# Widening the first expert product of a two-layer attention and feed-forward kernel from units of 4, 2 and 2 sequences to halves of 4

### Which function is being tuned?

```python
x = x + softmax(n @ ctx.T) @ ctx                        # cross attention, context of 77 rows
# first layer's feed-forward: latent attention of 16 heads, then all 8 experts
mla  = attention(n) @ o_w + o_b
p    = softmax(mla @ router_w + router_b); top 2 of 8, made to sum to 1 -> combine
h1   = gelu(einsum('bsd,edf->ebsf', mla, w1) + b1)      # e=8 experts, 128 -> 256
h2   = einsum('ebsf,efd->ebsd', h1, w2) + b2            # 256 -> 128
x    = x + n + 0.3 * sum_e combine[e] * h2[e]
x    = x + similarity_attention(n, ctx)                 # second layer's cross attention, w_sim, W_qv
x    = x + (gelu(n @ W1[7] + b1[7]) @ W2[7] + b2[7]) * softmax(n @ Wr.T)[7]   # one expert of 512
```

### Which lines change?

The first product and the gelu go over halves of 4 sequences: `m1:1` and `gelu:1` now cover units 1 and 2 together with 512 columns, and there is no `m1:2` and no `gelu:2`. The second product and the sums stay on units of 4, 2 and 2; `m2:2,e` reads the gelus that `m2:1,e` read. These must live until unit 2 is done, so the second half's gelus have a home for all eight experts (`hT1`) in `qbd`, which is dead after the attention. The last expert's gelus, which were in `qbd`, move to `kst` (unit 0) and `w1s` (units 1 and 2). A gelu of the second half no longer waits for a second product to free its slot. The text of the order is new from its first word to its last.

```diff
-        gT = qbd[:, 0:GROUPS // 2, :, :]...rearrange("p (c t) -> p c t", c=F1)
+        hT1 = qbd[:, :, :, :]...rearrange("p (e c t) -> p e c t", e=E0, c=F0)
+        gT_first = kst[:, :, 0:BATCH * S]...rearrange("p (c t) -> p c t", c=F1)
+        gT_rest = w1s[:, :, :]...rearrange("p (c t) -> p c t", c=F1)
         def h1_bank(k, c):
-            if k % 2 == 0 or k >= 2 * E0:
+            if k % 2 == 0:
                 return c
             return (6 if k < E0 else 4) + c
         plan = stages_of("""
-            warm:8 a_q:0 warm:5 z_sel:0 p1_parts:1 ...
+            spare warm:2 z_sel:0 warm:2 a_q:0 z_msp ...
             def gelu0(u, e):
-                    if k >= 2:
+                    if u == 0 and k >= 2:
                         act.wait_ge(s["h2_ps"], k - 1)
-                    act.activation(hT[:, k % 2, c, 0:n], ps[:, h1_bank(k, c), 0:n], ACT.Gelu,
+                    act.activation(hT1[:, e, c, :] if u else hT[:, k % 2, c, :], ps[:, h1_bank(k, c), :], ACT.Gelu,
             def m1(u, e, c):
-                pe.wait_ge(s["ao2_ok"], min(u, 1) + 1)
+                pe.wait_ge(s["ao2_ok"], u + 1)
-                    pe.wait_ge(s["gelu_ok"], F0 * (k - (2 if k <= 2 * E0 else 1)) + c + 1)
+                    pe.wait_ge(s["gelu_ok"], F0 * (k - 2) + c + 1)
-                dst, x = ps[:, h1_bank(k, c), 0:n], ao2[...][:, toks(u)]
+                dst, x = ps[:, h1_bank(k, c), :], ao2[:, u, :]
+            def h_of(u, e, c, i):
+                if u == 0:
+                    return hT[:, e % 2, c, i * S:(i + 1) * S]
+                a = (UNITS[u][0] - HALF + i) * S
+                return hT1[:, e, c, a:a + S]
             def m2(u, e):
-                pe.wait_ge(s["gelu_ok"], F0 * (k + 1))
+                pe.wait_ge(s["gelu_ok"], F0 * (min(u, 1) * E0 + e + 1))
             def xT2(u):
-                pe.wait_ge(s["gelu_ok"], F0 * E0 * (u + 1))
+                pe.wait_ge(s["gelu_ok"], F0 * E0 * (min(u, 1) + 1))
```

More of the change, by code:

```diff
@@ L276, in wide, with gT @@
             return lambda n: t.unsqueeze(2).to_broadcast([t.shape[0], t.shape[1], n])
+        def gT(u, c):
+            a = (UNITS[u][0] - HALF) * S
+            return gT_rest[:, c, a:a + UNITS[u][1] * S] if u else gT_first[:, c, :]
         def h1_bank(k, c):
-            if k % 2 == 0 or k >= 2 * E0:
+            if k % 2 == 0:
                 return c
@@ L302, in build @@
[L302 to L305, removed]
@@ L322, in build @@
-            m1:2,2,1 acc:2,0 fw1 p4_ln:1 m2:2,1 p4_hq:0 p4_norm:1 m1:2,3,0 m1:2,3,1 m2:2,2 p4_hh:0 acc:2,1 m1:2,4,0 m1:2,4,1
-            gelu:2,3 acc:2,2 gelu:2,4 p4_outd:0 gelu:2,5 p4_T:1 p5_ln:0 acc:2,3 p4_out:0 m2:2,3 m1:2,5,0 acc:2,4 gelu:2,6
-            p4_simd:1 m1:2,5,1 m2:2,4 acc:2,5 p4_exp:1 gelu:2,7 p4_nbm:1 p5_norm:0 m1:2,6,0 m1:2,6,1 p4_sim:1 m2:2,5 p4_probs:1
-            p4_mx:1 m1:2,7,0 m1:2,7,1 p5_T:0 m2:2,6 acc:2,6 acc:2,7 p4_pT:1 m2:2,7 p5_router:0 p4_hh:1 p4_ln:2 p4_hq:1 p5_f1:0,0
@@ L326, in build @@
-            p4_norm:2 p5_f1:0,1 p4_outd:1 p4_out:1 p5_f1:0,2 p4_T:2 p5_ln:1 p5_f1:0,3 p4_sim:2 p4_simd:2 x2b:2 p5_norm:1 p5_exp:0
-            p4_nbm:2 p5_f2:0,0 p4_mx:2 p4_exp:2 p4_probs:2 p5_f2:0,1 p5_prob:0 p4_pT:2 p5_T:1 p4_hq:2 p4_hh:2 p5_f2:0,2
-            p5_router:1 p4_outd:2 p5_exp:1 p4_out:2 p5_f1:1,0 p5_ln:2 p5_norm:2 p5_f1:1,1 p5_f2:0,3 p5_f1:1,2 p5_f1:1,3 p5_T:2
-            p5_prob:1 p5_f2:1,0 p5_router:2 p5_end:0 p5_end:1 p5_f1:2,0 p5_prob:2 p5_f1:2,1 p5_f1:2,2 p5_f1:2,3 p5_f2:1,1
@@ new lines, in build @@
+            m1:1,2,0 gelu:1,3 m1:1,2,1 x2_init:1 acc:0,7 m1:1,3,0 p4_ln:0 m1:1,3,1 acc:1,0 p4_norm:0 acc:1,1 gelu:1,4 m1:1,4,0
+            m1:1,4,1 acc:1,2 m1:1,5,0 m2:1,1 gelu:1,5 m2:1,2 acc:1,3 m1:1,5,1 m1:1,6,0 m1:1,6,1 p4_T:0 acc:1,4 m2:1,3 gelu:1,6
+            m2:1,4 p4_sim:0 gelu:1,7 m1:1,7,0 m1:1,7,1 m2:1,5 p4_exp:0 m2:1,6 p4_simd:0 p4_mx:0 x2b:0 m2:1,7 acc:1,5 x2b:1 acc:1,6
+            m2:2,0 p4_pT:0 p4_nbm:0 p4_probs:0 acc:1,7 p4_hq:0 p4_ln:1 acc:2,0 m2:2,1 p4_hh:0 m2:2,2 acc:2,1 p4_out:0 p4_T:1
@@ new lines, in build @@
+            p4_norm:1 acc:2,2 m2:2,3 p4_outd:0 p5_ln:0 acc:2,3 p4_simd:1 p5_norm:0 p4_sim:1 acc:2,4 acc:2,5 m2:2,4 m2:2,5 p4_nbm:1
+            p4_exp:1 p4_mx:1 p5_T:0 m2:2,6 p4_probs:1 m2:2,7 p4_pT:1 acc:2,6 acc:2,7 p5_router:0 p4_hq:1 p5_f1:0,0 p4_hh:1
+            p5_f1:0,1 p4_ln:2 p4_out:1 p5_f1:0,2 p4_T:2 p5_f1:0,3 p4_sim:2 p4_norm:2 p4_outd:1 p5_f2:0,0 p4_mx:2 p4_exp:2 p5_ln:1
+            p4_simd:2 p5_f2:0,1 p5_exp:0 p5_norm:1 p4_pT:2 p5_T:1 p4_hq:2 p4_nbm:2 p4_probs:2 p5_prob:0 p4_hh:2 p5_router:1
@@ L331, in build @@
+            p4_outd:2 p5_f2:0,2 p4_out:2 x2b:2 p5_exp:1 p5_ln:2 p5_f1:1,0 p5_f1:1,1 p5_f1:1,2 p5_norm:2 p5_f1:1,3 p5_f2:0,3 da:1
+            p5_T:2 p5_f2:1,0 p5_router:2 p5_f1:2,0 p5_end:0 p5_prob:1 p5_f1:2,1 p5_end:1 p5_f1:2,2 p5_prob:2 p5_f1:2,3 p5_exp:2
+            p5_f2:1,1 p5_f2:2,0 p5_f2:2,1 p5_end:2
         """)
```

56 lines of the change are left out of this document (28 added, 28 removed).

### Where does the old version spend its time?

The page is one execution under the profiler, slowest core; times in us unless marked ns, Lnnn a source line. Parts: engine busy times, 40 slices in busy tenths (PEclk is TensorE's granted clock), DMA queues, the critical chain, the costliest instruction groups (busy, mean ns, idle before and its releaser), DMA issues.

```text
span 158.5 us, 3986 instructions
## 1 busy us (share of the span) xinstructions
PE 146.0 (92%) x1288; PEld 118.0 (74%) x1296; DVE 109.3 (69%) x413; ACT 105.9 (67%) x238; POOL 50.5 (32%) x155
## 2 busy tenths in 40 slices
PE   7898995889999999999999999998999999999891
PEld 5676872555766557567998999997899889779780
DVE  3666999978877749832269656963764968687733
ACT  5697795368388677999489344657941894666480
POOL 7799500234244478594000001400430200400100
PEclk9999999999999999999999999999999999999999
DMA  3528700743557423100100000000000000000022
GB/s 100 156 76 271 203 2 0 149 115 74 113 155 181 104 50 54 19 2 4 35 0 4 0 0 0 4 0 2 0 4 0 2 6 0 0 0 2 4 67 65
DMA packets 11072, 8.03 MB, mean 51 GB/s; under 512 B 1867, under 2 KB 10155, under 8 KB 11051
## 3 DMA queue, kind: packets, MB, share of 16 engines
q1 hardware_dynamic: 11051, 7.76, 19.7%
HBM read 5.26 MB, written 1.70 MB: 44 GB/s over the span
## 4 chain that ended last, share of the span: by engine, by line
PE 49%; issue 21%; DVE 14%; ACT 7%; POOL 4%; DMA 2%; ACTq 1%; SPq 1%; POOLq 1%; DVEq 0%
PE ps L1098 47%; DVE qbd L876 2%; DVE nmax L882 2%; DMA x<-in_x_dram 2%; POOL rstd L571 2%; DVE stats L784 1%; DVE xn L799 1%; ACT pr L631 1%; ACT pexp L662 1%; POOL xn L565 1%; ACTq L58 1%; ACT L727 1%; DVE mv L788 1%; ACT mT L655 1%; DVE res L851 1%
## 5 line engine op out<-in xcount | busy, mean ns | idle before, releaser
L712 ACT ACTIVATE vpad<-ps,b1o 128x256 f32<-128x256 f32 (+1 forms) x48 | 23.3, 543 | 17.3 <-PE ps L1098 17.1
L1098 PE MATMUL ps<-w2s,vpad 128*128 128x128 f32 x256 | 32.4, 276 | 0.0
L1098 PEld LDWEIGHTS ps<-w2s,vpad 128*128 128x128 f32 x256 | 30.4, 192 | 0.8 <-issue 0.2
L995 DVE SCALAR_TENSOR_TENSOR vpad<-ps,comb,vpad 128x128 f32<-128x128 f32 x64 | 18.4, 343 | 10.3 <-PE ps L1098 10.1
L882 DVE TENSOR_REDUCE nmax<-ps 128x4 f32<-128x512 f32 x32 | 20.9, 685 | 5.5 <-PE ps L1098 5.4
L662 ACT ACTIVATE pexp<-ps 128x512 f32<-128x512 f32 x32 | 18.2, 594 | 2.5 <-PE ps L1098 1.9
L1098 PE MATMUL ps<-ao,w_lo 128*128 128x256 f32 (+1 forms) x48 | 16.4, 356 | 0.8 <-ACT vpad L712 0.8
L1098 PE MATMUL ps<-ao,w_hi 128*128 128x256 f32 (+1 forms) x48 | 14.6, 318 | 0.0
L565 POOL TENSOR_TENSOR xn<-vpad,bqv 128x256 f32<-128x256 f32 (+1 forms) x3 | 2.7, 915 | 36.5 <-DVE vpad L995 36.5
L571 POOL TENSOR_TENSOR rstd<-veps,power 128x2 f32<-128x2 f32 (+1 forms) x6 | 4.8, 808 | 28.2 <-DVE veps L794 28.2
L1098 PE MATMUL ps<-kst,qbd 128*128 128x128 bf16 x128 | 11.8, 219 | 2.1 <-DVE nmax L882 2.1
(11 more groups left out here) (228 smaller groups left out, 331.2 us busy)
## 6 DMA issues: line engine op xcount, KB each, us to landing
w1s<-in_L_ffn_w_dram SPq DMA_DIRECT2D x1, 1024.0 KB, 5.4
kst<-scratch_k SPq DMA_DIRECT2D x8, 72.0 KB
qbd<-scratch_q SPq DMA_DIRECT2D x8, 72.0 KB
w1s<-w1s SPq DMA_DIRECT2D x8, 64.0 KB
x<-in_x_dram SPq DMA_DIRECT2D x2, 192.0 KB, 3.6
scratch_q<-part SPq DMA_DIRECT2D x2, 144.0 KB, 2.6
scratch_k<-part SPq DMA_DIRECT2D x2, 144.0 KB, 2.5
wqv<-in_L_xattn_W_qv_dram SPq DMA_DIRECT2D x1, 256.0 KB, 3.2
```

The source lines that it names most:

```text
L712: act.activation(hT[:, k % 2, c, 0:n], ps[:, h1_bank(k, c), 0:n], ACT.Gelu, bias=b1o[:, e, c:c + 1]).then_inc(s["gelu_ok"], 1)
L995: dve.scalar_tensor_tensor(out=x2[:, a + i, :], in0=ps[:, 2 + k % 2, i * D:(i + 1) * D], scalar=comb[:, a + i, e:e + 1], in1=x2[:, a + i, ...
L1098: return nc.tensor.matmul(dst, lhsT, rhs, start=start, stop=stop)
```

### What were the times without the change?

| what | us |
|---|---|
| median of three runs | 160.07 |
| the profiled execution's own time | 160.33 |
| its span, first to last instruction | 158.5 |
| TensorE busy in it | 146.0 |
| VectorE busy | 109.3 |
| ScalarE busy | 105.9 |

### What did the forecast say?

TensorE's list of work sets the pace from the experts' start, until a VectorE and TensorE chain takes over in the last unit. Terms -0.34 - 0.64 - 0.3 = -1.28 from the median 160.07 give 158.8 us, range 157.6 to 160.4.

### Did it help?

Faster: a run takes 0.86% less time than it did.

Median 159.18 us (158.93 to 160.45, 20 runs) against 160.91 (159.86 to 162.63, 20 runs) on the same chip; the ratio of the fast executions, as recorded, is 0.9914 [0.9891, 0.9936]. The profiled execution took 159.4 us with a span of 157.6, 0.9 less than before. The medians differ by 1.73, more than the two profiles: executions of the kernel before scatter more.

A forecast was written before the change was run, and what follows sets the result against it.

The forecast's parts named there:

- Front: Before the attention, second group's output ahead of `setup`'s transposes: VectorE's spreading of queries starts earlier, -0.34 us (bounds 0 to 0.67).
- the early fills: ScalarE's zero fills ahead of the first statistics: covered by VectorE's wait for the input's transfer, cost nothing.
- Attention: Same products in another order with four more `hot`: 0, half a microsecond each way; `hot` cost 0.76 if uncovered.
- Width: Experts' first products of 512 columns instead of two of 256: about 0.01 each of 32 times, left out as 0.
- Switches: TensorE in the experts: 10 runs of first products instead of 18, 0.08 each, -0.64 us.
- Waits: Experts on TensorE: -0.48 for a gelu wait, -0.7 visible waits in the last unit, +0.9 waiting for VectorE; net -0.3 us.
- second working: Unit 0's chain, `p4_T:0` to `p5_T:0`: starts 2.8 us later, takes 20.1 instead of 24.2, ends 1.3 earlier; 0.94 trusted.
- Table load: ScalarE's moved load before the last expert's first gelu: hidden by 0.08 us ahead of `p5_f1:0,2`, otherwise up to 1.28.
- Tail: End of the kernel: last norm 16.0 us behind unit 2's last sum and 11.0 us ahead of the end.
- The third rival: Slower: unit 0's chain starts 2.8 us later and keeps its 24.2 us, delaying unit 2's last sum; 162.7 us, chance 0.13.
- the point of 21.7: Unit 0's chain, `p4_T:0` to `p5_T:0`, may take 21.7 us; each microsecond above is a microsecond slower.

### Why was the prediction right, and where not?

The time was right (158.8 forecast, 159.18 measured; span -0.9 against -1.28), and so were the landmarks of the experts: `p4_T:0` at 106.21 (about 106), `p5_T:0` at 125.99 (about 126), the last sum's end at 129.92 (about 130.2). None of the three terms of the sum had the right size: two measured nothing, and the third came out three times as large. That the total fits is luck in part. The median that the forecast counts from moved as well, from 160.07 (three executions) to 160.91 (twenty).

- **Front, -0.34: measured 0.** The step that failed is "the rest of its list up to the spreading of queries is the same work in another order". I had taken the spreading's bound from ScalarE's copy into `kst` and left out that this copy follows the split, which waits for the `part` copy. Before, that copy ended at 16.83 and the split began at 16.86: VectorE's wait of 0.67 had 0.03 of worth. In the changed kernel the copy ends at 17.02. ScalarE's copy and VectorE's split before, and the copy in the changed kernel:

```profile
16.36 0.47 ACT L641 ACTIVATE part<-ps,cols 128x256 bf16<-128x256 f32 x1 [0.35 <-PE ps L1098]
```
```profile
16.86 0.48 DVE L851 SCALAR_TENSOR_TENSOR res<-ps,cols,part 128x256 f32<-128x256 f32 x1
```
```profile
16.55 0.47 ACT L646 ACTIVATE part<-ps,cols 128x256 bf16<-128x256 f32 x1 [0.58 <-PE ps L1103]
```

  Ahead of these lines the new order lost a little: VectorE's norm at 13.74 comes 8.66 behind its second statistics (13.67 and 8.50 before), and no run shows why. It isn't the early fills, which were to cost nothing: the first norm of all comes 0.95 behind those statistics in both.
- **Attention, 0: measured about 0** (from the norm to the first m1, front and attention together are +0.04 and +0.16 against the profile of before, and the order of before differs by 0.17 between its own two).
- **Width, 0: measured 0.04.** Right.
- **Switches, -0.64: measured 0 (0.03 for eight runs).** The step that failed is "0.08 for each run of first products": it read one side of a border between two kinds of products.
- **Waits, -0.3: measured about -1.0**, worked out as 76.39 - 75.43 = 0.96 between the two runs with products of 256 columns, the same homes, and the two orders (gelus and table loads differ as well); what the tail gave back (below) is already off it. The homes by themselves gave 0.16. The sign was right, the size was not: at 109.28, where 0.48 is flagged, TensorE lost 0.63 (0.75 from start to start for 0.12). How the 0.96 splits among the moved steps and the wider gelus was not tried, and stays open. The prediction's second working was nearer: it took unit 0's chain to be 4.1 shorter and `p5_T:0` 1.3 earlier, but trusted only 0.94 of that. The chain got 4.4 shorter (24.17 to 19.78) and `p5_T:0` 1.34 earlier, although 0.6 of the 4.1 were switches, which measured nothing.
- **Table load, hidden by 0.08: measured 0.09 paid.** `p5_f1:0,2` follows `p5_f1:0,0` by 2.81 (2.72 before), without a flagged wait. ScalarE of the changed kernel:

```profile
131.64 0.39 ACT L750 ACTIVATE qk<-ps 128x256 f32<-128x256 f32 x1 [0.38 <-PE ps L1103]
132.04 1.28 ACT L765 ACT_TABLE_LOAD   x1
133.34 1.27 ACT L765 ACTIVATE kst<-ps,cols 128x512 f32<-128x512 f32 x2
```

  From the load's start at 132.04 to the gelu's at 133.34 the switch takes 1.30 (1.29 in the earlier trace rows). The Trainium skill (ScalarE: Activation LUTs, What ACT_TABLE_LOAD costs) gives 2.66 with a drain of 1.38, of which nothing shows here: the copy ahead of the load ends at 132.03.
- **Tail.** 11.0 behind the last norm, as said. But from the last sum to the last norm it is 16.65 and not 16.0: `p4_pT:1` moved behind the last second product, so `p5_f1:0,0` starts 1.44 behind the last sum's end (0.90 before). That took back 0.54 of the 1.55 by which the sum came earlier, and the table load the 0.09. The prediction would have called itself wrong if the tail grew by the load; it grew mostly by that move.
- **The third rival** did not come, but its mechanism is real. With the old order the chain from `p4_T:0` to `p5_T:0` takes 23.5 (107.68 to 131.22), 1.8 above the point of 21.7 from which it was to decide; the loss was 2.24. In the changed kernel the chain takes 19.8.

### What carries over to other kernels?

A border between two kinds of products has two sides: sum start to start over both before a switch is given a price. A wait that is removed is worth only the distance to the next input of the same instruction or of those behind it; look that up first. When work that covers a chain is taken away, look at the order of the engine that the chain waits for as well: the same products were 2.2 us slower in the old order and 1.2 us faster in the new. A total that comes out right can hide terms that were all wrong: check each term by a run of its own.
